# Eight units begun while the input loads, and fifteen matmuls on a copy of the input ahead of the first real one

### What is the reference?

```python
def layer(x, W, b):          # x: (8, 64, 128, 512), W: (512, 512), b: (512,)
    return x + tanh(einsum('btsd,do->btso', group_norm(x), W) + b)

def group_norm(v, G=32, eps=1e-5):       # over the 8192 tokens and 16 channels of each group
    g = v.reshape(B, H, W, G, C // G)
    m = mean(g, axis=(1, 2, 4)); s = var(g, axis=(1, 2, 4))
    return ((g - m) / sqrt(s + eps)).reshape(v.shape)

x = layer(x, L0_conv_W, L0_conv_b)
x = layer(x, L1_conv_W, L1_conv_b)
```

### What does the change do?

Eight units are begun in the load instead of six, and 16 items instead of 12 stand ahead of the first item on tile 3. Six of the units are evicted and resumed later instead of four. The split input has four slots for the first 26 items instead of the first 12, since the other four slots lie over the partial sums of units 4 and 5. ScalarE copies a chunk of the input into the low part of slot 3, and TensorE runs 15 matmuls on that copy into a bank that the first real matmul on it overwrites. The order of the load's work on each engine is rewritten, and the owed statistics of the resumed units are spread differently over VectorE's later work.

```diff
-EARLY = 6
-KEPT_AFTER = {0: 0, 1: 0, 2: 1, 3: 1}
-RESUMED = (3, 2, 1, 0)
-EARLY_ITEMS = [(0, 0), (1, 0), (2, 0), (3, 0), (2, 1), (3, 1), (4, 0), (4, 1), (5, 0), (5, 1), (4, 2), (5, 2),
-               (4, 3), (5, 3), *((u, k) for u in RESUMED for k in range(KEPT_AFTER[u] + 1, KT))]
+EARLY = 8
+KEPT_AFTER = {0: 0, 1: 0, 2: 0, 3: 1, 4: 1, 5: 2}
+RESUMED = (5, 4, 3, 2, 1, 0)
+EARLY_ITEMS = [(0, 0), (1, 0), (2, 0), (3, 0), (4, 0), (3, 1), (4, 1), (5, 0), (5, 1), (6, 0), (6, 1), (5, 2), (6, 2),
+               (7, 0), (7, 1), (7, 2), (6, 3), (7, 3), *((u, k) for u in RESUMED for k in range(KEPT_AFTER[u] + 1, KT))]
...
-SHORT_RING = 12
+SHORT_RING = 26
+WARMING = 15
-POOL_HIGHS = [(2, 0), (3, 0), (4, 0), (4, 1), (5, 0), (5, 1)]
-POOL_UNITS = (*RESUMED, *range(CHUNKS - 4, CHUNKS))
+POOL_HIGHS = [(2, 0), (3, 0), (4, 0), (5, 0), (5, 1), (6, 0), (6, 1), (7, 0), (7, 1), (7, 2)]
+POOL_UNITS = (*RESUMED[2:], *range(CHUNKS - 4, CHUNKS))
...
         @block.tensor
         def _(pe):
+            pe.wait_ge(warm_data, 1)
+            for n in range(WARMING):
+                matmul = pe.matmul(acc[1][KT - 1][:, :], x_lo(KT - 1)[:, 0:P], x_lo(KT - 1), start=True, stop=True)
+            matmul.then_inc(warmed, 1)
             for u, k, o in steps:
...
             sum_input(0, 0)
             sum_input(0, 1)
+            act.activation(x_lo(KT - 1), ring[:, 0, SUMMED.start], ACT.Copy).then_inc(warm_data, 1)
             high(0, 0)
             split_w(0, 0)
             high(1, 0)
             sum_input(1, 0)
             keep_part(0)
+            sum_input(1, 1)
             keep_part(1)
-            sum_input(1, 1)
-            high(2, 1)
+            keep_part(2)
+            high(3, 1)
             split_w(0, 1)
-            high(3, 1)
+            high(4, 1)
             sum_input(2, 0)
-            keep_part(2)
+            keep_part(3)
             sum_input(2, 1)
-            keep_part(3)
-            high(4, 2)
+            keep_part(4)
+            high(5, 2)
             split_w(0, 2)
-            high(5, 2)
+            high(6, 2)
             sum_input(3, 0)
             sum_input(3, 1)
-            high(4, 3)
+            keep_part(5)
+            high(6, 3)
             split_w(0, 3)
...
             def low(u, k):
                 s = slots[u, k]
+                if (u, k) == (3, 0):
+                    dve.wait_ge(warmed, 1)
...
```

More of the change, by code:

```diff
@@ L30 @@
 GROUPS_IN_Q = Q // PER_GROUP
-EARLY = 6
-KEPT_AFTER = {0: 0, 1: 0, 2: 1, 3: 1}
-RESUMED = (3, 2, 1, 0)
-EARLY_ITEMS = [(0, 0), (1, 0), (2, 0), (3, 0), (2, 1), (3, 1), (4, 0), (4, 1), (5, 0), (5, 1), (4, 2), (5, 2),
-               (4, 3), (5, 3), *((u, k) for u in RESUMED for k in range(KEPT_AFTER[u] + 1, KT))]
-HALVES = {(0, False): 0, (1, False): 1, (2, False): 0, (3, False): 1, (4, False): 0, (5, False): 1,
-          (3, True): 0, (2, True): 1, (1, True): 0, (0, True): 1}
-SHORT_RING = 12
-POOL_HIGHS = [(2, 0), (3, 0), (4, 0), (4, 1), (5, 0), (5, 1)]
-POOL_UNITS = (*RESUMED, *range(CHUNKS - 4, CHUNKS))
+EARLY = 8
[3 more added lines that the diff above has]
+               (7, 0), (7, 1), (7, 2), (6, 3), (7, 3), *((u, k) for u in RESUMED for k in range(KEPT_AFTER[u] + 1, KT))]
+HALVES = {(0, False): 0, (1, False): 1, (2, False): 0, (3, False): 1, (4, False): 0, (5, False): 1,
+          (6, False): 0, (7, False): 1,
+          (5, True): 0, (4, True): 1, (3, True): 0, (2, True): 1, (1, True): 0, (0, True): 1}
+IN_SLOTS = (4, 5)
+SHORT_RING = 26
+WARMING = 15
+POOL_HIGHS = [(2, 0), (3, 0), (4, 0), (5, 0), (5, 1), (6, 0), (6, 1), (7, 0), (7, 1), (7, 2)]
+POOL_UNITS = (*RESUMED[2:], *range(CHUNKS - 4, CHUNKS))
 PIECES = [1, 6, 3, 2, 2, 1, 1]
@@ L107, in preact_conv_stack @@
         w_lo.append(sb("w_lo1", [P, KT, CHANNELS], F32R))
-        x_parts = sb("x_parts", [P, 2, SLOTS, CHUNK], F32R)
-        x_hi, x_lo = x_parts[:, 0], x_parts[:, 1]
+        x_parts = [sb("x_parts0", [P, 2, KT, CHUNK], F32R)]
+        with nc.sbuf_tensor("late_sums", [P, 2, KT, CHUNK], F32) as late_sums:
+            pass
+        x_parts.append(sb("x_parts1", [P, 2, KT, CHUNK], F32R))
         th = sb("th", [P, TH_SLOTS, CHUNK])
         more_sums = sb("more_sums", [P, KT, CHUNK])
-        parts = [early_sums[:, 0], early_sums[:, 1], th, more_sums]
+        parts = [early_sums[:, 0], early_sums[:, 1], th, more_sums, late_sums[:, 0], late_sums[:, 1]]
         bias = sb("bias", [P, LAYERS * KT])
-        stats = [sb("input_stats", [P, KT, len(COUNTED) * BN + BN // 2]), sb("sum_stats", [P, KT, CHUNKS * BN])]
+        with nc.sbuf_tensor("input_stats", [P, KT, len(COUNTED) * BN + BN // 2], F32) as input_stats_tile:
+            pass
+        stats = [input_stats_tile, sb("sum_stats", [P, KT, CHUNKS * BN])]
         centre = sb("centre", [P, KT, 2])
@@ L126, in preact_conv_stack @@
         spread = sb("spread", [P, 2, GROUPS_IN_Q, PER_GROUP])
-        moments = sb("moments", [P, LAYERS, KT, 2, Q])
+        moments = sb("moments", [P, KT, 2, Q])
+        unused_terms = sb("unused_terms", [P, SUMMED_TOKENS], mybir.dt.uint8)
         var_eps = sb("var_eps", [P, LAYERS, KT])
@@ L152, in preact_conv_stack @@
         steps_done = sem("steps_done")
+        warm_data = sem("warm_data")
+        warmed = sem("warmed")
         part_kept = sem("part_kept")
@@ L220, in bank_read, with x_hi, x_lo, slot_free @@
             return (tanh_done, output_count[v, o]) if v in POOL_UNITS else sum_made(v, o)
+        def x_hi(s):
+            return x_parts[s // KT][:, 0, s % KT]
+        def x_lo(s):
+            return x_parts[s // KT][:, 1, s % KT]
+        def slot_free(u, k):
+            before = slot_before[u, k]
+            if before:
+                return steps_done, last_use[before]
+            if slots[u, k] >= KT:
+                return sum_made(IN_SLOTS[0], KT - 1)
+            return None
         def th_of(u, o):
@@ L287, in high @@
                 pool.wait_ge(mean_ready, k + 1)
-                if slot_before[u, k]:
-                    pool.wait_ge(steps_done, last_use[slot_before[u, k]])
-                pool.tensor_scalar(x_hi[:, slots[u, k]], ring[:, k, u], moments[:, 0, k, 0, 0:1], None, ALU.add)\
+                if slot_free(u, k):
+                    pool.wait_ge(*slot_free(u, k))
+                pool.tensor_scalar(x_hi(slots[u, k]), ring[:, k, u], moments[:, k, 0, 0:1], None, ALU.add)\
                     .then_inc(pool_hi_ready, 1)
@@ L296, in _ @@
             high(4, 0)
+            high(5, 0)
             invert(0, 1)
-            high(4, 1)
-            high(5, 0)
             high(5, 1)
+            high(6, 0)
+            high(6, 1)
             invert(0, 2)
+            high(7, 0)
+            high(7, 1)
+            high(7, 2)
             invert(0, 3)
@@ L327, in _ @@
                 s = slots[u, k]
-                pe.matmul(bank, w_lo[l][:, k, cols], x_hi[:, s], start=opens(u, k), stop=False)
-                pe.matmul(bank, w_hi[l][:, k, cols], x_lo[:, s], start=False, stop=False)
-                pe.matmul(bank, w_hi[l][:, k, cols], x_hi[:, s], start=False, stop=closes(u, k)).then_inc(steps_done, 1)
+                pe.matmul(bank, w_lo[l][:, k, cols], x_hi(s), start=opens(u, k), stop=False)
+                pe.matmul(bank, w_hi[l][:, k, cols], x_lo(s), start=False, stop=False)
+                pe.matmul(bank, w_hi[l][:, k, cols], x_hi(s), start=False, stop=closes(u, k)).then_inc(steps_done, 1)
         @block.scalar
@@ L334, in sum_input @@
             def sum_input(k, i):
-                halves = ring[:, k, SUMMED.start:SUMMED.stop].rearrange("p c t -> p (c t)").rearrange("p (h t) -> p h t", h=2)
-                terms = x_parts[:, :, KT:].rearrange("p h s t -> p h (s t)")[:, :, 0:SUMMED_TOKENS // 2]
+                halves = ring[:, k, SUMMED.start:SUMMED.stop].rearrange("p c t -> p (c t)")
+                terms = unused_terms[:, :]
                 if i == 0:
@@ L360, in high @@
                     act.wait_ge(mean_ready, tile(l, k) + 1)
[L361 to L364, removed]
+                if slot_free(u, k):
+                    act.wait_ge(*slot_free(u, k))
+                act.activation(x_hi(slots[u, k]), ring[:, k, chunk_of(u)], ACT.Identity,
+                               bias=moments[:, k, 0, 0:1]).then_inc(hi_ready, 1)
             def keep_part(u):
@@ L412, in _ @@
             keep_part(0)
+            sum_input(1, 1)
             keep_part(1)
-            sum_input(1, 1)
-            high(2, 1)
+            keep_part(2)
+            high(3, 1)
             split_w(0, 1)
-            high(3, 1)
+            high(4, 1)
             sum_input(2, 0)
-            keep_part(2)
+            keep_part(3)
             sum_input(2, 1)
-            keep_part(3)
-            high(4, 2)
+            keep_part(4)
+            high(5, 2)
             split_w(0, 2)
-            high(5, 2)
+            high(6, 2)
             sum_input(3, 0)
             sum_input(3, 1)
-            high(4, 3)
+            keep_part(5)
+            high(6, 3)
             split_w(0, 3)
```

(95 more changed lines are left out.)

### What did one profiled run look like?

One profiled execution on the slowest core, in us unless ns is written; L12 is line 12 of the kernel. 1 busy time (PEld: TensorE's weight loads), 2 busy tenths in 40 slices (PEclk: granted clock), 3 DMA queues, 4 the chain that ended last, 5 costly groups with the idle time before them and its releaser, 6 DMA issues.

```text
span 392.9 us, 4216 instructions; the slowest of 8 cores (389.8 to 392.9 us)
## 1 busy us (share of the span) xinstructions
PE 355.2 (90%) x1536; PEld 291.7 (74%) x1536; DVE 257.9 (66%) x458; ACT 205.5 (52%) x299; POOL 60.1 (15%) x51
## 2 busy tenths in 40 slices
PE   0049599899999999999998999999999999999996
PEld 0037487688888888888886788888888888888884
DVE  0486888976689998898578864555545444455432
ACT  0757776965754544445435654454554544445432
POOL 0051230000499000005475000000000000000000
PEclk9999699999999999999999999999999999999999
DMA  7999994100000000000000022222112222222223
GB/s 170 322 309 310 313 326 150 27 2 0 1 2 0 2 0 0 2 0 0 3 1 0 3 107 107 108 107 77 68 71 108 108 107 107 108 107 107 108 94 119
DMA packets 18452, 35.92 MB, mean 91 GB/s; under 512 B 1024, under 2 KB 1024, under 8 KB 18432
## 3 DMA queue, kind: packets, MB, share of 16 engines
q1 hardware_dynamic: 18432, 35.66, 27.4%
HBM read 18.88 MB, written 16.78 MB: 91 GB/s over the span
## 4 chain that ended last, share of the span: by engine, by line
PE 75%; DVE 10%; POOL 4%; ACT 3%; DMA 3%; issue 2%; SPq 1%; POOLq 0%; ACTq 0%
PE acc L328 25%; PE acc L329 25%; PE acc L330 25%; DMA ring<-x 3%; POOL ring L283 2%; ACT x_parts L345 2%; DVE x_parts L553 2%; DVE input_stats L479 2%; DVE w_lo L546 1%; SPq L240 1%; DVE per_channel L513 1%; POOL rstd L278 1%; ACT w_hi L353 1%; DVE sum_stats L487 0%; DVE group_stats L521 0%
## 5 line engine op out<-in xcount | busy, mean ns | idle before, releaser
L328 PE MATMUL acc<-x_parts,w_lo 128*128 128x512 f32 x512 | 202.0, 395 | 33.9 <-DVE w_lo L546 31.6
L329 PE MATMUL acc<-x_parts,w_hi 128*128 128x512 f32 x512 | 201.3, 393 | 0.0
L330 PE MATMUL acc<-x_parts,w_hi 128*128 128x512 f32 x512 | 201.1, 393 | 0.0
L553 DVE SCALAR_TENSOR_TENSOR x_parts<-ring,moments,x_parts 128x512 fp32r<-128x512 f32 x128 | 102.6, 820 | 91.7 <-ACT x_parts L363 87.5
L363 ACT ACTIVATE x_parts<-ring,moments 128x512 fp32r<-128x512 f32 x122 | 86.8, 722 | 135.1 <-PE acc L330 116.4
L328 PEld LDWEIGHTS acc<-x_parts,w_lo 128*128 128x128 f32 x512 | 97.5, 190 | 56.4 <-DVE x_parts L553 35.9
L330 PEld LDWEIGHTS acc<-x_parts,w_hi 128*128 128x128 f32 x512 | 97.4, 190 | 20.6
L329 PEld LDWEIGHTS acc<-x_parts,w_hi 128*128 128x128 f32 x512 | 97.4, 190 | 20.0
L560 DVE TENSOR_TENSOR ring<-ring,acc 128x512 f32<-128x512 f32 x96 | 62.0, 681 | 15.6 <-ACT acc L382 15.6
L382 ACT ACTIVATE acc<-acc,bias 128x512 f32<-128x512 f32 x96 | 62.4, 656 | 16.5 <-PE acc L330 15.8
L487 DVE BATCH_NORM_STATS2 sum_stats<-ring 128x6 f32<-128x512 f32 x64 | 39.8, 677 | 2.3 <-POOL ring L283 2.2
(11 more groups left out here) (30 smaller groups left out, 49.7 us busy)
## 6 DMA issues: line engine op xcount, KB each, us to landing
out<-ring SPq DMA_DIRECT2D x15, 1024.0 KB, 4.3
ring<-x SPq DMA_DIRECT2D x4, 1536.0 KB, 17.2
ring<-x SPq DMA_DIRECT2D x8, 512.0 KB, 14.3
ring<-x SPq DMA_DIRECT2D x12, 256.0 KB, 13.0
ring<-x SPq DMA_DIRECT2D x4, 768.0 KB, 18.3
w_raw<-w SPq DMA_DIRECT2D x8, 256.0 KB, 11.7
out<-ring SPq DMA_DIRECT2D x4, 256.0 KB, 2.0
bias<-b SPq DMA_DIRECT2D x1, 4.0 KB, 11.6
```

The costliest lines, as they stand in the source:

```text
L328: pe.matmul(bank, w_lo[l][:, k, cols], x_hi[:, s], start=opens(u, k), stop=False)
L329: pe.matmul(bank, w_hi[l][:, k, cols], x_lo[:, s], start=False, stop=False)
L330: pe.matmul(bank, w_hi[l][:, k, cols], x_hi[:, s], start=False, stop=closes(u, k)).then_inc(steps_done, 1)
L553: dve.scalar_tensor_tensor(x_lo[:, s], ring[:, k, chunk_of(u)], moments[:, layer_of(u), k, 0, 0:1], x_hi[:, s].bitcast(F32), ALU.add, ALU. ...
```

### How fast was the old version?

| what | value |
|---|---|
| time, median of 3 runs | 394.61 us (394.34 to 394.95) |
| time of the profiled execution | 394.72 us |
| its span on the slowest core (core 3) | 392.9 us |
| TensorE busy | 355.2 us (90%), 1536 matmuls |
| TensorE idle ahead of line 328 | 33.9 us, of it 31.6 us released by the split weights (line 546), 25.4 us the longest |
| VectorE, ScalarE, GpSimd busy | 257.9, 205.5, 60.1 us |
| VectorE add or merge of 128x512 (line 560), mean | 681 ns |
| ScalarE sum of 128x3072 (line 345), mean | 2855 ns |
| granted TensorE clock from 40 to 50 us, and from 50 to 60 us | 0.66, 1.00 |

### What was expected?

TensorE was taken to bound the kernel, busy 10.00 of every 10 us once fed. The load was to give 9 us, less 1.5 us for added work: 394.6 - 7.6 = 387.0 us, range 384.0 to 391.5.

### Did it help?

Faster: a run takes 1.7% less time than it did.

The changed kernel takes 388.39 us, the median of four runs (386.70 to 388.99), against 394.78 us for the kernel before in the same comparison: a ratio of 0.9834, 95% interval 0.9811 to 0.9857, so 6.4 us between the medians, and 1.7% by the ratio. The profiled execution took 388.41 us; its slowest core, core 7, has a span of 386.6 us, against 392.9 us before. Runs in which one die was disturbed are left out in all that follows; where this leaves few runs, the text says how many.

A forecast was written before the change was run, and what follows sets the result against it.

The forecast's parts named there:

- TensorE bounds the kernel behind the load, so what the load gives reaches the end: Behind the load, up to the turn of the layers: TensorE paces everything, so all that is left of the gain reaches the end.
- Fifteen matmuls on a copy make the start quick, worth 2.5 us: At the start of the load: the first real matmul comes 0.5 us late but runs fast, about 2.5 us gained.
- A fifth item fills the wait for tile 1, which starts at 41.3 us, and the clock then stays up, worth 2.5 us more: At tile 1: a 2.7 us item fills the wait; start at 41.3 instead of 43.41 us, unslowed clock worth 2.5 us more.
- Five items reach past tile 3, so its wait vanishes: At tile 3 in the load: five items reach past it, so the 2.24 us wait for its weights vanishes.
- Take off 1.5 us, as VectorE falls behind in the resumed units: In the resumed units: eight more ScalarE evictions, eight VectorE merges of 0.68 us and slot sharing cost 1.5 us.
- the sixteenth item end near 72 us instead of 81: At the end of the load's items: sixteen items end near 72 us, where before they would near 81, 9 us gained.

### Why was the prediction right in its sum and wrong in three of its terms?

The main cause of the gain is the work that stands ahead of tile 3. TensorE can begin tile 3 only at 65 to 70 us, and must have enough to do until then. The kernel before had twelve items for it, stood still for 2.24 us on its slowest core, and began tile 3 at 70.16 us; the changed kernel has sixteen. This is shown by what was taken away or done alone: without the fifteen matmuls the changed kernel still took 386.85 us (two runs), so the eight units and sixteen items with their new order give all of the gain; with the fifteen matmuls alone added, the kernel before took 394.2 us, against 394.6 us beside it (a ratio of 0.9999, interval 0.9982 to 1.0017); with the new order of ScalarE's second sum added to that, it took 395.1 us, although tile 1 then came 2.8 us earlier. In that last kernel tile 3 waits for its own load on all eight cores, and TensorE waits up to 5.2 us for tile 3. What still parts it from the changed kernel's 388.39 us are the further units and items, with all that they need. In the traces, fourteen items are done by 68.20 us instead of 76.15 us. The number of items was not tried apart from the buffers, the evictions and the order of work that it needs.

The prediction said 387.0 us, in a range of 384.0 to 391.5, and 388.39 us were measured. (It takes 1.5 from 9 us and subtracts 7.6; the difference is rounding.) Its steps, one by one:

- *TensorE bounds the kernel behind the load, so what the load gives reaches the end.* Right: from 68.20 us to the turn of the layers at 206 us TensorE had no idle time, and 6.27 of the 7.95 us gained by then are in the span.
- *Fifteen matmuls on a copy make the start quick, worth 2.5 us.* This step failed. The clock did what was forecast, and the first real matmul was quick. But the gain did not lie on the path. In the mean of the eight cores the first real matmul came 0.7 us later with the fifteen matmuls than without them (25.0 against 24.3 us); the quick items behind it then waited for a bank to be evicted and for tile 1's weights, so tile 1 began only 0.7 us earlier, and the fourteenth item ended only 0.3 us earlier. Taking the fifteen matmuls out cost nothing. Adding them to the kernel before gave nothing either: the slowest core began tile 3 at 68.51 us instead of 70.16, but waited 3.16 us for it instead of 2.24 us, and the clock then fell, so that the rest of the layer took 1.07 us more. The Trainium skill, "TensorE: Matmul & The Clock Gate", section "Back-to-back issue gap", gives N / 1.2 GHz for the isolated gap between matmuls on a cold array, and N / 2.4 GHz and 2.5 ns on a warm one, an estimate of 0.427 and 0.216 us for 512 columns. The trace agrees with the first (0.43 us) and has 0.227 us for the second. For pairs of a weight load and a matmul the same section of the Trainium skill states about 131 ns at 512 columns; the matmuls here are such pairs and stand 0.227 us apart, and the measurement decides.
- *A fifth item fills the wait for tile 1, which starts at 41.3 us, and the clock then stays up, worth 2.5 us more.* Right: tile 1 started at 41.04 us on the slowest core, after 0.59 us of waiting instead of 3.95, and the granted clock from 40 to 50 us was 1.00 instead of 0.66. It was 1.00 there on all eight cores without the fifteen matmuls, too. But an earlier tile 1 by itself gave nothing, as the kernel with the new order and twelve items shows (395.1 us).
- *Five items reach past tile 3, so its wait vanishes.* This step failed as well. The wait for tile 3's weights vanished, but not the wait at that place. The fifteenth item, (7, 1) (chunk 7, tile 1), waited 1.81 us for the low part of its input, which VectorE made only after tile 3's statistics, and on two cores the clock then fell to its lower level, 1.6 us more (137.93 us for the 600 matmuls that follow, against 136.3 us on the other cores). With this low part and the next one moved ahead of the last two chunks of those statistics the kernel took 385.1 us (two runs), and TensorE was busy at full clock from 60 to 80 us. The prediction looked at weights and banks as what items wait for, and not at the order in which VectorE makes the low parts.
- *Take off 1.5 us, as VectorE falls behind in the resumed units.* Wrong in place: VectorE was busy 10.00 of 10 us from 130 to 140 us and TensorE never waited for it there. The loss of about that size, 1.68 us against the kernel before over the same 600 matmuls, was the slow clock at 70 us.

So the total came near partly by luck. The prediction had the sixteenth item end near 72 us instead of 81, a gain of 9 us; on the slowest cores it ended at 75.4 us instead of 81.7, a gain of 6.3 us. The 3.4 us between 72 and 75.4 are the wait for the low part and the slow clock, which the sum did not have. The 1.5 us that it did take off, for the resumed units, were not lost, and this made up for almost half of them.

The Trainium skill, "Perfetto Trace Analysis", section "Optimization Strategies", advises to optimize those engines on the critical path that keep the matmul engine waiting. The runs agree: moving two operations of VectorE took the changed kernel from 388.39 to 385.1 us (two runs), while making TensorE's own start quick left the kernel before where it was (a ratio of 0.9999).

### What carries over to other kernels?

While input is loading, ask first when each piece can be used at the earliest, and then how much work the bounding engine has until that time; making that work quicker, or starting it sooner, was worth nothing here where it then ran out. Add a gain only after following it to the next wait that something else sets, here tile 1's weights and then tile 3's. When one stall is filled, look at the in-order queue of every engine that prepares the filler: work for the waiting engine that stands behind a long chain in that queue is the next stall.

### What did the runs show of the hardware?

The granted clock is not to be read alone at the start. In the changed kernel without the fifteen matmuls it stands at 1.00 from 20 to 30 us, while the first matmuls there are 0.43 us apart, the distance of the lower level; the distance between starts tells it.

The clock could fall late after a wait, and the length of the wait alone did not tell whether. In the kernel before, the first matmul behind the 3.95 us wait for tile 1 was slow already. In the changed kernel core 7 waited 1.81 us, ran six matmuls quickly, and then slowed to 0.43 us for each from 69.7 to 72.7 us. Core 0, with a wait of 0.61 us at that place, stayed at full clock; but in the kernel before, the slowest core waited 2.24 us for tile 3 and stayed at 1.00 from 70 to 80 us.

A sum on ScalarE that writes 128x3072 unused terms as bytes takes 2860 ns, against 2855 ns for writing them as 4-byte numbers: the width of the output did not matter there.
